# The last stage's fourth expert fetched by DMA instead of copied by VectorE

## Chip, cores and metric

One core of a Trainium2 chip. The metric is the device time of one launch in microseconds (us); the median of several runs is what is compared.

## What is computed

Four layers follow one another on 128 graphs of 64 nodes with 128 features (8192 tokens). The change touches the last, a mixture of eight experts with two chosen per graph. Cut to what matters:

```python
x = x + _L0_gnn_ref(layernorm(x), adj, ...)        # stage A
x = x + _L0_ffn_ref(layernorm(x), ...)             # stage B
x = x + _L1_gnn_ref(layernorm(x), adj, ...)        # stage C
x = x + _L1_ffn_ref(layernorm(x), ...)             # routing R, then stage D

def _L1_ffn_ref(x, Wr, br, W1, b1, W2, b2, gamma, beta):
    logits = mean(x, axis=1) @ Wr + br                 # one row a graph
    ...                                                # softmax, load scale, softmax
    top_w, top_i = top_k(rw_tok, 2); top_w = softmax(top_w)
    h = gelu(einsum('nd,edf->enf', xf, W1) + b1)       # 8 experts, 128 -> 256
    y = einsum('enf,efd->end', h, W2) + b2             # 256 -> 128
    out = sum over the two chosen experts of top_w * y
    return layer_norm(out + x, gamma, beta)
```

## The kernel before

The 8192 tokens lie in 64 tiles of 128 (two graphs each), in 16 groups of four tiles. Every engine runs a hand-written program of its own; semaphores tie them together. `over_groups` unrolls some groups at the start and end of a stage and loops over the others in pairs.

Stage D computes, of each tile, only the chosen experts: two graphs with two experts each, so four expert products a tile. All eight experts' weights lie in SBUF in WEXP, 256 KB an expert (128 partitions of 1024 fp16 values: W1 and W2, high and low halves). [...] The trace names slots 0 and 1 WEXP (they reuse its first pieces), slot 2 WORK, slot 3 SLOT. The numbers of the experts stand in IDX; an engine reads them into registers with TENSOR_LOAD (line 366).

For a tile n with place t in its group, the engines do this:

- SyncE (`d_body`, lines 430 to 440): at the start of a group it reads the group's expert numbers for places 0 to 2 of the four (`FETCHED = 3`), one TENSOR_LOAD each. Then, tile by tile, it waits until the slot is free (`D_y` of tile n-4: that tile's second product is done) and issues three DMAs, SBUF to SBUF, 256 KB each (line 436). Each issue has a register instruction ahead of it that forms the address. After the fourth tile it waits for an output group three groups back and stores it (line 440).
- VectorE (`d_copy`, line 1156) copies the fourth expert, for a tile two ahead of the one it works on, between weighing (`d_weigh`, line 1135) and the low half of the hidden values (`d_lo`, line 1142). It reads its expert numbers itself, two tiles at a time.
- TensorE (`d_hidden`, lines 1399 to 1413) waits for the fetches and the copy, then makes the hidden values: biases (line 1397) and 24 products of 64 columns. ScalarE applies GELU twice (lines 742, 744), VectorE forms the low half. TensorE's `d_out_product` makes y from them, and VectorE weighs y.
- TensorE's order per tile is `d_out_product(n-2)`, `d_hidden(n)`, `d_sum(n-3)`. So y of tile n comes after the hidden product of tile n+1.
- Per group, layer norm: statistics on VectorE, the root, gamma, beta and the sum on GpSimd, the shift on ScalarE.

Of the kernel before, what the change touches and what calls it, by code (L numbers as in the profile page):

```python
# [75 lines left out]
def behind(g, t, k):  # L76

    return g.plus((t - k) // PER), (t - k) % PER


def reached(eng, sem, count):

    if not isinstance(count, int) or count > 0:
        eng.wait_ge(sem, count)  # L84


def over_groups(eng, body, lead, tail):


    pairs = (GROUPS - lead - 1) // 2  # L90
    for n in range(lead):
        body(Group(0, n))
    with eng.Fori(0, pairs) as i:
        body(Group(i, lead))
        body(Group(i, lead + 1))
    for n in range(lead + 2 * pairs, GROUPS + tail):
        body(Group(0, n))


def build(nc, x_in, adj_in, eps_in, gw1_in, gb1_in, rms_in, gw2_in, gb2_in, fw1_in, fb1_in, wg_in,  # L100
# [7 lines left out]
    def sem(name):  # L108
        return ctx.enter_context(nc.semaphore(name))
# [22 lines left out]
    with ctx:  # L132
# [85 lines left out]
        a2 = Carve(WORK[:, 0:WORK_A])  # L218
# [47 lines left out]
        for k in ("C", "E"):  # L266
# [20 lines left out]
        SLOT = [v.rearrange("p (k w) -> p k w", k=2 * TOPK)  # L287
                for v in (WEXP[:, 0:4].rearrange("p a b -> p (a b)"), WEXP[:, 4:8].rearrange("p a b -> p (a b)"),
                          WORK[:, 0:2048].bitcast(F16), SLOT3[:].bitcast(F16))]
# [60 lines left out]
            "diagonal", "rows", "go")}  # L350
        fetched = [sem(f"D_fetched_{t}") for t in range(PER)]
        DD = {k: sem("D_" + k) for k in (
            "copied", "h", "hi", "lo",
            "y", "yw", "sum",
            "mv", "veps", "rstd", "nb", "norm",
            "gam", "xb", "out")}
# [2 lines left out]
        adj_view = adj_in.rearrange("(t two) n m -> two n t m", two=2)  # L359
        out_view = out.rearrange("(t two) n d -> (two n) t d", two=2)  # L360

        FETCHED = 3

        def experts_of(n, count, k, kind):

            return nc.values_load_multi_w_load_instructions(
                IDX[0:1, k, bass.ds(n, count)], engines=[kind],
                min_val=0, max_val=EXPERTS - 1, skip_runtime_bounds_check_because="stage R clamps them")[1]

        def expert_weights(e):  # L370
            return WEXP[:, bass.ds(e + L1_PIECE, 1), :].rearrange("p a b -> p (a b)")
# [8 lines left out]
        def _(sp):  # L380
# [49 lines left out]
            def d_body(g):  # L430
                if g.live():
                    experts = [experts_of(g.tile(0), PER, k, mybir.EngineType.SP) for k in range(FETCHED)]
                    for t in range(PER):
                        reached(sp, DD["y"], g.tile(t) - 3)
                        for k in range(FETCHED):
                            sp.dma_start(SLOT[t][:, k], expert_weights(experts[k][t])).then_inc(fetched[t], 16)
# [315 lines left out]
        def _(dve):  # L752
# [141 lines left out]
            g0 = Group(0, 0)  # L894
# [235 lines left out]
            def d_weigh(g, t):  # L1130
                n = g.tile(t)
                dve.wait_ge(DD["y"], n + 1)
                reached(dve, DD["sum"], n - 1)
                w = WTOP[:, bass.ds(n, 1), :].rearrange("p a (b e) -> p (a b) e", e=TOPK).unsqueeze(3).broadcast_to([P, 2, TOPK, NODES])
                nc.vector.tensor_tensor(D_WEIGHTED[t % 2].rearrange("p e b n -> p b e n"),  # L1135
                                        PS[:, 2 + t % 2, 0:2 * TOPK * NODES].rearrange("p (b e n) -> p b e n", b=2, e=TOPK), w, ALU.mult).then_inc(DD["yw"], 1)

            def d_lo(g, t):
                n = g.tile(t)
                dve.wait_ge(DD["hi"], n + 1)  # L1140
                reached(dve, DD["y"], n - 3)
                nc.vector.tensor_tensor(D_GL[t].rearrange("p a b c -> p (a b c)"), PS[:, 6 + t % 2, :],  # L1142
                                        D_GH[t].rearrange("p a b c -> p (a b c)"), ALU.subtract).then_inc(DD["lo"], 1)

            def d_stats(g):
                dve.wait_ge(DD["sum"], g.tile(PER))
                reached(dve, DD["norm"], g.n)
                statistics(lambda t: PS[:, 4 + g.parity, t * D:(t + 1) * D], NORM["D"]["st"], NORM["D"]["mv"], NORM["D"]["ve"], DD["mv"], DD["veps"], g.n + 1)

            def d_shift(g):  # L1150
                dve.wait_ge(DD["rstd"], g.n + 1)
                nc.vector.scalar_tensor_tensor(D_NB, NORM["D"]["mv"][:, :, 0], -1.0, NORM["D"]["rs"], ALU.mult, ALU.mult).then_inc(DD["nb"], 1)

            def d_copy(g, t, e):
                reached(dve, DD["y"], g.tile(t) - 3)
                nc.vector.tensor_copy(SLOT[t][:, FETCHED], expert_weights(e)).then_inc(DD["copied"], 1)

            def d_body(g):
                for t in range(PER):
                    g2, t2 = behind(g, t, 2)  # L1160
                    a2, ta2 = behind(g, t, -2)
                    if t % 2 == 0 and a2.live():
                        experts = experts_of(a2.tile(ta2), 2, FETCHED, mybir.EngineType.DVE)
                    if g2.live():
                        d_weigh(g2, t2)
                    if a2.live():
                        d_copy(a2, ta2, experts[t % 2])
                    if g.live():
                        d_lo(g, t)
                    if t == 3 and g.plus(-1).live():  # L1170
                        d_stats(g.plus(-1))
                    if t == 0 and g.plus(-2).live():
                        d_shift(g.plus(-2))

            for t, e in enumerate(experts_of(0, 2, FETCHED, mybir.EngineType.DVE)):
                d_copy(g0, t, e)
            over_groups(dve, d_body, 2, 2)


        @block.tensor  # L1180
        def _(pe):
            pe.wait_ge(const_done, 1)

            def product(dst, lhs, rhs, start=True, stop=True):

                nc.tensor.matmul(dst, lhs[0], rhs[0], start=start, stop=False)  # L1186
                nc.tensor.matmul(dst, lhs[0], rhs[1], start=False, stop=False)  # L1187
                return nc.tensor.matmul(dst, lhs[1], rhs[0], start=False, stop=stop)  # L1188
# [69 lines left out]
            g0 = Group(0, 0)  # L1258
# [135 lines left out]
            def biases(dst, n, at, start=True):  # L1394

                pick = CHOSEN[:, bass.ds(n, 1), :].rearrange("p a b -> p (a b)").unsqueeze(2).broadcast_to([P, 2 * TOPK, NODES])
                nc.tensor.matmul(dst, EBIAS[:, at:at + P], pick, start=start, stop=False)  # L1397

            def d_hidden(g, t):
                n = g.tile(t)  # L1400
                reached(pe, DD["hi"], n - 1)
                pe.wait_ge(fetched[t], (g.n + 1) * FETCHED * 16)
                pe.wait_ge(DD["copied"], n + 1)
                at = bass.ds(n, 1)
                for c in range(FCH):
                    biases(PS[:, t % 2, c * 2 * P:(c + 1) * 2 * P], n, c * P, start=(c == 0))
                for k in range(2 * TOPK):
                    graph = slice(k // TOPK * NODES, (k // TOPK + 1) * NODES)
                    x = (ADJH[:, at, graph].rearrange("p a b -> p (a b)"), ADJL[:, at, graph].rearrange("p a b -> p (a b)"))
                    for c in range(FCH):  # L1410
                        w = [SLOT[t][:, k, i + c * P:i + (c + 1) * P] for i in W1_AT]
                        last = product(PS[:, t % 2, (c * 2 * TOPK + k) * NODES:(c * 2 * TOPK + k + 1) * NODES], w, x, start=False, stop=(k == 2 * TOPK - 1 and c == FCH - 1))
                last.then_inc(DD["h"], 1)
# [24 lines left out]
            def d_body(g):  # L1438
                for t in range(PER):
                    g2, t2 = behind(g, t, 2)  # L1440
                    g3, t3 = behind(g, t, 3)
                    if g2.live():
                        d_out_product(g2, t2)
                    if g.live():
                        d_hidden(g, t)
                    if g3.live():
                        d_sum(g3, t3)
# [24 lines left out]
```

## Time and profile before

| what | value |
|---|---|
| median of 3 runs | 966.0 us (959.63, 966.0, 968.64) |
| the profiled execution's own time | 966.09 us |
| its span, first to last instruction | 964.3 us |
| TensorE busy | 861.8 us, 89% |
| VectorE busy | 740.6 us, 77% |
| ScalarE busy | 389.5 us, 40% |
| GpSimd busy | 253.7 us, 26% |
| mean granted TensorE clock | 0.951 |

The table covers all four stages; stage D takes the last fifth of the span, from about 760 us. The shares of busy time mix stages with different limits, so what counts here are the rows of that last stretch. SyncE has no busy time in such a table, since issuing a DMA isn't counted as busy; its rows are those marked SPq.

### The profile page before, as it was taken

The page shows a single profiled execution, that of the slowest core. Times are in us where ns is not written, and L with a number is a line of the kernel's source. Part 1 is how long each engine was busy: PE and PEld are TensorE (multiplying, and loading weights), DVE is VectorE, ACT ScalarE, POOL GpSimd, SP SyncE. Part 2 cuts the span into 40 slices and gives each one's busy share as a digit, 9 for nine tenths or more (in the row PEclk, how much of TensorE's full clock was granted, in tenths as well). Part 3 has the DMA queues.
Part 4 walks back from the last instruction along what each step waited for, and adds up shares of the span by engine and source line. Part 5 has one row for each costly group of instructions (what it writes and reads, how often), then busy time and mean ns, then how long its engine had stood idle before and what let it go on. Part 6 is the DMA issues. An engine that isn't in the chain of part 4 may idle for free. (4 is left out here: it accounts for less than half of the span.)

```text
span 964.3 us, 25261 instructions
## 1 busy us (share of the span) xinstructions
PE 861.8 (89%) x8460; PEld 524.2 (54%) x8460; DVE 740.6 (77%) x2566; ACT 389.5 (40%) x815; POOL 253.7 (26%) x273
## 2 busy tenths in 40 slices
PE   2899999996999999999999999999993388988883
PEld 1566666663444544444444444444441387878873
DVE  4788888866578888888889888888876456776763
ACT  2677777775212333123331232222301245545543
POOL 3565665651001010110101011010001004544444
PEclk9899999996999999999999999999995599999998
DMA  3811111000000000000000000000000367888872
GB/s 96 216 35 33 33 33 33 17 2 1 1 1 1 1 2 1 0 0 0 0 0 0 0 0 0 0 0 0 0 1 0 130 263 286 303 313 314 306 275 80
DMA packets 63156, 66.92 MB, mean 69 GB/s; under 512 B 13660, under 2 KB 38148, under 8 KB 63112
## 3 DMA queue, kind: packets, MB, share of 16 engines
q1 hardware_dynamic: 62144, 65.55, 19.5%
q10 hardware_dynamic: 968, 0.79, 0.2%
q8 instruction: 26, 0.43, 0.2%
q14 instruction: 18, 0.15, 0.0%
HBM read 11.80 MB, written 4.19 MB: 17 GB/s over the span
## 5 line engine op out<-in xcount | busy, mean ns | idle before, releaser
L1303 PE MATMUL PS<-WEXP,WORK 128*128 128x512 f16 x1536 | 348.3, 384 | 0.0
L474 POOL TENSOR_TENSOR WORK<-WORK,NEGH 128x4 f32<-128x4 f32 (+1 forms) x144 | 115.2, 803 | 608.8 <-DVE WORK L803 533.5
L1303 PEld LDWEIGHTS PS<-WEXP,WORK 128*128 128x128 f16 x1536 | 146.4, 99 | 198.1 <-issue 35.1
L665 ACT ACTIVATE WORK<-PS,FB 128x512 f32<-128x512 f32 x64 | 43.4, 678 | 155.0 <-PE PS L1188 155.0
L966 DVE SCALAR_TENSOR_TENSOR WORK<-PS,WORK 128x128 f32<-128x128 f32 x384 | 104.6, 342 | 0.0
L808 DVE TENSOR_SCALAR WORK<-X,WORK 128x128 f32 (+1 forms) x256 | 71.8, 344 | 3.2 <-POOL WORK L474 3.0
L742 ACT ACTIVATE PS<-PS 128x512 f32<-128x512 f32 x64 | 37.7, 589 | 90.2 <-PE PS L1188 90.2
L1142 DVE TENSOR_TENSOR WORK<-PS,WORK 128x512 f16<-128x512 f32 x64 | 44.0, 688 | 39.1 <-ACT WORK L744 38.7
L1397 PE MATMUL PS<-CHOSEN,EBIAS 128*128 (+1 forms) x192 | 43.4, 281 | 29.6 <-DMA WEXP<-WEXP 20.0
L797 DVE BATCH_NORM_STATS2 WORK<-X 128x6 f32 (+1 forms) x256 | 55.4, 279 | 12.3 <-DMA WORK<-adj 10.8
L966 DVE SCALAR_TENSOR_TENSOR WORK<-PS,WORK,X 128x128 f32<-128x128 f32 x64 | 22.5, 351 | 49.9 <-PE PS L1303 48.9
L626 ACT ACTIVATE WORK<-PS 128x512 f16<-128x512 f32 x64 | 38.2, 597 | 50.9 <-PE PS L1188 50.3
L873 DVE TENSOR_TENSOR WORK<-PS,WORK 128x512 f16<-128x512 f32 x64 | 44.0, 688 | 11.2 <-ACT WORK L636 11.2
L684 ACT ACTIVATE WORK<-PS,WORK 128x128 f16<-128x128 f32 x64 | 18.2, 367 | 80.3 <-PE PS L1188 80.3
L858 DVE SCALAR_TENSOR_TENSOR WORK<-PS,WORK,RMSW 128x512 f32<-128x512 f32 x64 | 47.6, 743 | 0.7 <-POOL WORK L474 0.7
L916 DVE TENSOR_TENSOR WORK<-WORK 128x512 f16<-128x512 f32 x64 | 42.8, 686 | 6.1 <-ACT WORK L668 5.2
L1186 PE MATMUL PS<-GW2H,WORK 128*128 128x128 f16 x256 | 47.3, 223 | 0.0
L1188 PE MATMUL PS<-GW2H,WORK 128*128 128x128 f16 x256 | 46.7, 220 | 0.0
L1187 PE MATMUL PS<-GW2L,WORK 128*128 128x128 f16 x256 | 46.7, 220 | 0.0
L1135 DVE TENSOR_TENSOR WORK<-PS,WTOP 128x256 f32<-128x256 f32 x64 | 26.8, 419 | 25.3 <-issue 16.4
L1245 PE MATMUL PS<-IDENT,WORK 128*128 128x128 f32 x256 | 39.4, 277 | 2.9 <-ACT WORK L644 2.4
L668 ACT ACTIVATE WORK<-WORK 128x512 f16<-128x512 f32 x64 | 40.4, 631 | 3.0
(240 smaller groups left out, 2277.4 us busy)
## 6 DMA issues: line engine op xcount, KB each, us to landing
WEXP<-WEXP SPq DMA_DIRECT2D x96, 256.0 KB, 2.3
WORK<-WEXP SPq DMA_DIRECT2D x48, 256.0 KB, 2.3
SLOT<-WEXP SPq DMA_DIRECT2D x48, 256.0 KB, 2.3
X<-x SPq DMA_DIRECT2D x16, 256.0 KB, 2.8
out<-WORK SPq DMA_DIRECT2D x16, 256.0 KB, 2.4
WORK<-adj SPq DMA_DIRECT2D x32, 64.0 KB, 2.6
XN<-L_ffn_Wd SPq DMA_DIRECT2D x4, 512.0 KB, 6.4
XN<-L_ffn_W SPq DMA_DIRECT2D x1, 1024.0 KB, 7.5
```

The costliest lines, as they stand in the source:

```text
L474: nc.gpsimd.tensor_tensor(dst, src, NEGH[:, 0:k], ALU.pow).then_inc(s_out, 1)
L665: nc.scalar.activation(B_H[:, c], PS[:, 5 + c % 2, :], ACT.Gelu, bias=FB1[:, c:c + 1], scale=UNSCALE).then_inc(B["gelu"], 1)
L797: nc.vector.bn_stats(st[:, t], tiles(t))
L808: last = nc.vector.tensor_scalar(dst(t), tiles(t), mv[:, t, 0:1], rs[:, t:t + 1], ALU.subtract, ALU.mult)
L858: nc.vector.scalar_tensor_tensor(A_H[t1], PS[:, 2 + t1 % 2, :], A_RS[t1 % 2][:, 0:1], RMSW[:], ALU.mult, ALU.mult).then_inc(A["norm"], 1)
L873: nc.vector.tensor_tensor(A_HL[t2 % 2], PS[:, 4 + t2 % 2, :].rearrange("p (a b) -> p a b", b=P), A_HH[t2 % 2], ALU.subtract).then_inc(A["h ...
L966: ins = nc.vector.scalar_tensor_tensor(sum_e, y, gate, x_tile(g)(t) if e == 0 else sum_e, ALU.mult, ALU.add)
L1142: nc.vector.tensor_tensor(D_GL[t].rearrange("p a b c -> p (a b c)"), PS[:, 6 + t % 2, :], D_GH[t].rearrange("p a b c -> p (a b c)"), ALU.s ...
L1186: nc.tensor.matmul(dst, lhs[0], rhs[0], start=start, stop=False)
L1187: nc.tensor.matmul(dst, lhs[0], rhs[1], start=False, stop=False)
L1188: return nc.tensor.matmul(dst, lhs[1], rhs[0], start=False, stop=stop)
L1303: last = nc.tensor.matmul(y[k], lhs[:, c, s], WEXP[:, 2 * c + k, w * PIECE:(w + 1) * PIECE], start=False, stop=(c == CH - 1 and lhs is hl))
```

## The change

SyncE fetches all four experts of a tile: `FETCHED` becomes 4, so it reads four rows of numbers a group and issues four DMAs a tile. VectorE's copies, their TENSOR_LOADs and the semaphore `copied` go, and TensorE waits for the fetches alone, 64 semaphore counts a group instead of 48.

```diff
         DD = {k: sem("D_" + k) for k in (
-            "copied", "h", "hi", "lo",
+            "h", "hi", "lo",
...
-        FETCHED = 3
+        FETCHED = 4
...
-            def d_copy(g, t, e):
-                reached(dve, DD["y"], g.tile(t) - 3)
-                nc.vector.tensor_copy(SLOT[t][:, FETCHED], expert_weights(e)).then_inc(DD["copied"], 1)
-
             def d_body(g):
                 for t in range(PER):
                     g2, t2 = behind(g, t, 2)
-                    a2, ta2 = behind(g, t, -2)
-                    if t % 2 == 0 and a2.live():
-                        experts = experts_of(a2.tile(ta2), 2, FETCHED, mybir.EngineType.DVE)
                     if g2.live():
                         d_weigh(g2, t2)
-                    if a2.live():
-                        d_copy(a2, ta2, experts[t % 2])
                     if g.live():
                         d_lo(g, t)
...
-            for t, e in enumerate(experts_of(0, 2, FETCHED, mybir.EngineType.DVE)):
-                d_copy(g0, t, e)
             over_groups(dve, d_body, 2, 2)
...
                 pe.wait_ge(fetched[t], (g.n + 1) * FETCHED * 16)
-                pe.wait_ge(DD["copied"], n + 1)
```

On SyncE, in the loop of stage D, the last tile of a group and the turn to the next group stand like this before. The rows named ISA form an address (or hold a wait), and the name in brackets is the semaphore waited for.

```order
L436 ISA [waits D_y]
L436 DMA SLOT3<-WEXP 128x1024
...
L439 REGISTER_ALU
L440 ISA [waits D_out]
L440 DMA out<-WORK 128x4x128
L366 ISA
L366 TENSOR_LOAD IDX
...
L84 REGISTER_ALU
L436 ISA [waits D_y]
```

The same tile and the turn before it in the changed kernel:

```order
L366 ISA
L366 TENSOR_LOAD IDX
L84 REGISTER_ALU
L436 ISA [waits D_y]
...
L436 DMA SLOT3<-WEXP 128x1024
L436 ISA
L436 DMA SLOT3<-WEXP 128x1024
L436 ISA
L436 DMA SLOT3<-WEXP 128x1024
L436 ISA
L436 DMA SLOT3<-WEXP 128x1024
L439 REGISTER_ALU
```

Between two waits for `D_y` there were three pairs of address and DMA, and there are now four; between the store and the next group's first wait there were three TENSOR_LOADs, and there are four.

On VectorE, one tile in the loop, as a piece of the difference:

```order
 L1135 ISA [waits D_sum,D_y]
 L1135 TENSOR_TENSOR WORK<-PS,WTOP 128x2x2x64
-L1156 ISA [waits D_y]
-L1156 COPY SLOT3<-WEXP 128x1024
 L1140 REGISTER_ALU
 L84 REGISTER_ALU [waits D_hi]
 L1142 TENSOR_TENSOR WORK<-PS,WORK 128x512 [waits D_y]
-L366 ISA
-L366 TENSOR_LOAD IDX
```

The copy stood between weighing and the low half of the next tile; these two now follow each other.

## Rows read from the trace of the kernel before

**Rows 1.** Nine groups of stage D: busy us of each engine, clock, DMA share, GB/s

```profile
core 0: us, PE busy (x) PEld busy (x) DVE busy (x) ACT busy (x) POOL busy (x), PEclk, DMA share, GB/s
807.95:907.92 99.97, 87.56 (x2076) 83.84 (x2073) 71.02 (x199) 51.58 (x109) 45.09 (x37) 1.00 0.82 307
```

**Rows 2.** SyncE's timeline, one group: start, us, line, issue, count

```profile
838.94 0.39 SPq L440 DMA_DIRECT2D out<-WORK  x1
841.33 3.86 SPq L436 DMA_DIRECT2D WEXP<-WEXP  x6
845.40 1.80 SPq L436 DMA_DIRECT2D WORK<-WEXP  x3
847.87 1.79 SPq L436 DMA_DIRECT2D SLOT<-WEXP  x3
849.92 0.38 SPq L440 DMA_DIRECT2D out<-WORK  x1
852.52 1.86 SPq L436 DMA_DIRECT2D WEXP<-WEXP  x3
```

**Rows 3.** SyncE's waits, the same nine groups: us in total, times, longest

```profile
SPq L436 <- PE PS L1188: 4.1, 9, 0.5
```

**Rows 4.** SyncE's waits over the whole stage

```profile
SPq L436 <- PE PS L1188: 14.3, 17, 3.7
```

**Rows 5.** TensorE's waits at the hidden product's biases, the nine groups

```profile
PE PS L1397 <- DMA WEXP<-WEXP: 10.9, 8, 1.7
```

**Rows 6.** The fetches' issues, whole stage: ns min/median/max; us from issue to landing

```profile
L436 SPq DMA_DIRECT2D WEXP<-WEXP x96: 506/512/1402, 761.3 to 936.4; - x96
L436 SPq DMA_DIRECT2D WORK<-WEXP x48: 492/508/1091, 765.3 to 938.4; - x48
L436 SPq DMA_DIRECT2D SLOT<-WEXP x48: 485/502/1359, 767.3 to 941.1; - x48
...
DMA to landing us min/median/max: 2.2/2.3/4.5
```

**Rows 7.** SyncE's timeline, the first group of stage D

```profile
761.30 3.90 SPq L436 DMA_DIRECT2D WEXP<-WEXP  x6
```

**Rows 8.** SyncE's register loads of expert numbers: ns min/median/max

```profile
L366 SPq TENSOR_LOAD <-IDX x48: 293/482/653, 759.9 to 932.7; - x48
```

**Rows 9.** VectorE in stage D, groups by line: busy us, mean ns, idle before

```profile
L1142 DVE TENSOR_TENSOR WORK<-PS,WORK 128x512 f16<-128x512 f32 x62 | 42.6, 688 | 35.2 <-ACT WORK L744 34.8
L1156 DVE COPY WEXP<-WEXP 128x1024 f16 x32 | 26.8, 839 | 1.0 <-DVE WTOP L1125 1.0
...
L1156 DVE COPY WORK<-WEXP 128x1024 f16 x16 | 6.7, 418 | 0.2
L1156 DVE COPY SLOT<-WEXP 128x1024 f16 x16 | 6.7, 417 | 0.0
```

**Rows 10.** ScalarE in the nine groups, columns as in the group above

```profile
L744 ACT ACTIVATE WORK<-PS 128x512 f16<-128x512 f32 x37 | 22.2, 599 | 0.0
L742 ACT ACTIVATE PS<-PS 128x512 f32<-128x512 f32 x36 | 21.3, 591 | 47.8 <-PE PS L1188 47.8
```

**Rows 11.** Two stretches of one group, columns as in the first group of rows

```profile
841.33:842.33 1.00, 1.00 (x33) 0.97 (x29) 1.00 (x2) 0.00 (x0) 0.83 (x2) 1.00 0.00 0
842.83:848.83 6.00, 4.55 (x114) 4.35 (x112) 4.51 (x17) 1.86 (x5) 2.57 (x3) 1.00 0.97 374
```

**Rows 12.** The same nine groups: DMA packets, MB, share of the 16 engines

```profile
q1 hardware_dynamic: 20344, 30.71, 81.7%
```

**Rows 13.** SyncE's timeline, the last fetches of the stage

```profile
939.51 2.13 SPq L436 DMA_DIRECT2D SLOT<-WEXP  x3
```

**Rows 14.** An idle stretch of TensorE and the one after it, columns as above

```profile
921.36:924.65 3.29, 0.00 (x0) 0.00 (x0) 2.20 (x11) 0.00 (x0) 1.58 (x2) 1.00 0.86 325
924.65:928.05 3.40, 3.35 (x39) 3.14 (x40) 0.76 (x2) 1.08 (x2) 0.00 (x0) 0.50 0.59 221
```

## The prediction

> **What bounds the kernel now.** I first read the stretch of stage D by windows, then the waits there, and last SyncE's own timeline, because a DMA issue is not counted as busy and SyncE is in no busy table. Nine groups in the steady part take 99.97 us, 11.11 us a group [rows 1]. In them TensorE is busy 87.56 / 9 = 9.73 us a group, VectorE 7.89, ScalarE 5.73, and the DMA engines 82% of the time: no engine fills its stretch. What TensorE waits for is the landing of fetches, eight of nine times those into the WEXP slots, that is at the first tile of a group [rows 5]. So the question is why fetches start no earlier, and that is read from SyncE. In one group [rows 2] its first issue is at 841.33 and the next group's first at 852.52, 11.19 us later. Six issues take 3.86 us and three take 1.80; with 0.51 us for one issue [rows 6] that is a step of (1.80 - 0.51) / 2 = 0.65 us from issue to issue. From the end of the third tile's issues (847.20) to the fourth tile's first there is 0.67 us, most of it a wait. The store is issued at 849.92, and then 2.2 us pass to the next fetch: three register loads and the loop's branch. SyncE's waits for a free slot come to 4.1 us in these nine groups, 0.46 a group [rows 3], and to 14.3 us in the whole stage [rows 4]. So of 11.11 us SyncE works through instructions for about 10.65: **SyncE's issuing bounds the stage**, with almost no room.
>
> Is the 0.65 us a cost of the instruction, or does it show that the DMA engines push back? The stage's first issues meet idle DMA queues and have the same step, (3.90 - 0.51) / 5 = 0.68 us [rows 7]; so do those after the pause at 841.33 to 842.33, in which nothing moved [rows 11]. The shortest issue is 0.485 us, whatever the queue [rows 6]. I take it as SyncE's own price.
>
> **The change, part by part.** All sums are against the profiled execution, 966.09 us (span 964.3), which is 0.1 us from the median of the runs.
>
> *Added: 64 issues on SyncE*, 16 groups with four more each, address instruction included, at 0.65 us: 64 x 0.65 = **41.7 us**. Nothing hides them, since SyncE does one thing at a time and is the engine that the others wait for. Bounds: 0.64 to 0.68 us a step, 41 to 43.5.
>
> *Added: 16 register loads on SyncE*, one a group. A load takes 0.29 to 0.65 us, median 0.48 [rows 8], and the later ones of a turn are the shorter; with its address step I take 0.45, so 16 x 0.45 = **7.2 us**, bounds 5 to 10.
>
> *Removed: SyncE's waits for a free slot*, 14.3 us [rows 4]. Slot t is free when y of tile n-4 is done. Call s(n) the first issue of tile n. With four fetches the last is issued at s + 3 x 0.65 = 1.95 us and lands 2.3 us later [rows 6]. TensorE makes y(n) after the hidden product of n+1, and a tile's whole work on TensorE is 9.73 / 4 = 2.43 us [rows 1], so y(n) is done by about s(n+1) + 1.95 + 2.3 + 2.43 = s(n+1) + 6.7. SyncE comes back to that slot three tiles after s(n+1), and a tile now takes 4 x 0.65 + 0.1 = 2.7 us, so at s(n+1) + 8.1 or, with the turn of a group between, some 3.7 us later still. It finds the slot free with 1.4 us or more to spare. Before, the same sum gives y at 1.3 + 2.3 + 2.43 = 6.0 against 3 x 2.05 = 6.15: no slack, which is why small waits stand in every group. GELU and the low half (0.59 + 0.60 + 0.69 = 1.88 us, [rows 9, 10]) fit beside the hidden product of the next tile, now 2.7 us later. I let all of the waits go: **-14.3 us**; if the late landings (up to 4.5 us [rows 6]) still reach SyncE, some 3 us stay.
>
> *Removed: 64 copies on VectorE*, 26.8 + 6.7 + 6.7 = 40.2 us of its busy time, and its register loads [rows 9]. VectorE's low halves mostly waited for ScalarE (34.8 of their 35.2 us of idle time), so a freed VectorE waits longer for the same thing. At most this brings y earlier, and SyncE will no longer wait for y. **0 us.** TensorE's wait for the copies goes with them; no row shows TensorE held by a copy: 0.
>
> *The ends.* The stage's first issue moves by one load (in the 7.2). The last fetch's landing was late before, in a busy queue; its first issue of three is at 939.51, they take 2.13 us where three usually take 1.8 [rows 13]. The layer norm after it is unchanged. I take **-1 us**.
>
> Sum: 41.7 + 7.2 - 14.3 - 1 = +33.6, so 966.1 + 33.6 = 999.7. From the other side: 16 x 15 steps of 0.65 plus 0.15 a group for tile turns give 158.4; the turns, from a group's last issue to the next group's first, take about 3.3 us now (849.15 to 852.52 [rows 2]) and 0.45 more with the fourth load, so 15 x 3.75 = 56.3, less about 0.65 in each of the three that have no store, gives 54.3; from 761.6 the last issue starts at 974.3, against 941.1 before [rows 13], 33 us later, so some 998. I take **999 us**. A steady group should then take 9.9 + 3.75 = 13.65 us instead of 11.11.
>
> **The skill, weighed.** The trace shows issue and transfer at the same price: 0.65 us a step, and a transfer keeps the DMA engines busy for 0.70 us: the 30.71 MB of those groups are 117 transfers of 0.262 MB, in 0.817 x 99.97 us [rows 1, 12]. The Trainium skill, DMA: Bandwidth & Descriptors, section Issuing engines are not separate DMA queues, says the opposite of an issue's weight: all queues end on the same 16 DMA engines, and the time a sequencer needs to start a DMA is usually small beside the DMA. By that, the DMA engines and not SyncE would set the pace, which is the first rival below.
>
> **The rivals.**
>
> *The DMA engines bind, issues hide behind them.* Then a group takes 17 transfers x 0.70 = 11.9 us, 0.8 more than now, so 16 x 0.8 = +13: **979 us**. For it: the share is 0.97 while SyncE issues [rows 11]. Against: the same step stands with idle queues [rows 7, 11], and the turn leaves the DMA engines without work. 4%.
>
> *TensorE's clock falls at each turn.* The turn from the last tile's landing to the next group's first will be 3 x 0.65 + 3.75 = 5.7 us, with 2.43 us of work in it: about 3.2 us idle. In the trace TensorE stood still for 3.29 us and the next 3.40 us had the granted clock at 0.50, its lower level of 1.2 GHz [rows 14]. Half speed for 3.4 us puts TensorE 1.7 us behind; against the slack of 1.4 us little of it reaches SyncE (0.3 x 15 = 5 us), but if nothing of it is absorbed, 15 turns cost 25 us: **1024 us**. Between these I leave 6% beyond my range.
>
> *Faster: the copies were on the path.* If the low halves held y back, and SyncE could issue four fetches in the time it has, up to half of the copies' 40.2 us comes back: **946 us**. It decides at the issue's price: 15 steps and a turn of 3.75 us fit into 11.11 us only under (11.11 - 3.75) / 15 = 0.49 us a step, less than the median issue alone takes [rows 6]. 3%.
>
> *No change*, if the loads and issues overlap with what SyncE waits for: only 14.3 us of waits are there to take 48.9 us of work. About **966 us**, 2%.
>
> **How the numbers follow.** SyncE-bound as summed: 85%, with 992 to 1010 as its own span (loads at 5 or 10 us, waits kept or gone, half-clock stretches up to 6 us, and a median that moves with the chip by some 4 us as its runs do). The range of 988 to 1012 takes in these ends; below it lie the first, third and fourth rival, above it the clock. Within 1% of the time before is about what a measurement of this kernel can't tell from no change; slower by over 1% has my case, the clock, and the first rival: 0.95. Same 0.02, faster 0.03.
>
> **What would show it.** In the changed kernel's trace: issues still 0.65 us apart, four a tile; a steady group 13.6 to 13.8 us; SyncE's waits for slots near 0 (under 4 us); TensorE's waits for fetches far longer, its busy time unchanged and so its idle time in the stage up by about 33 us; VectorE's busy time down by 40 us with no gain; a DMA share near (17 x 0.70) / 13.65 = 0.87. I am wrong if issues come closer together than 0.6 us, if SyncE still waits much for y, or if the granted clock is at its lower level for long in this stage.

## The result, and the profile after

| | median of runs, us | lowest to highest |
|---|---|---|
| before | 965.85 (4 runs) | 959.63 to 968.64 |
| changed | 1010.3 (4 runs) | 1009.03 to 1011.1 |

The changed kernel takes 1.0468 times as long, 95% interval 1.0416 to 1.0521. Its profiled execution took 1009.5 us (span 1007.8), 43.4 more than that of before. A slot, below, is one of four places in SBUF, `SLOT[t]`, in which the four experts of a tile are brought together.

SyncE's timeline of one steady group in the changed kernel, which answers to [rows 2]:

```profile
929.24 0.38 SPq L440 DMA_DIRECT2D out<-WORK  x1
932.09 5.17 SPq L436 DMA_DIRECT2D WEXP<-WEXP  x8
937.46 2.46 SPq L436 DMA_DIRECT2D WORK<-WEXP  x4
940.06 2.47 SPq L436 DMA_DIRECT2D SLOT<-WEXP  x4
942.81 0.39 SPq L440 DMA_DIRECT2D out<-WORK  x1
945.59 5.20 SPq L436 DMA_DIRECT2D WEXP<-WEXP  x8
```

From 932.09 to 945.59 a group takes 13.50 us. Four issues take 2.46 us, a step of (2.46 - 0.51) / 3 = 0.65 us, unchanged. No gap is left between the tiles: SyncE works through its list without a wait. From the end of the store's issue to the next fetch it is 2.39 us at 942.81 and 2.47 at 929.24, where it was 2.0 to 2.2: the fourth load adds about 0.3.

The stretch of three such groups, in the columns of [rows 1]:

```profile
904.99:945.59 40.60, 30.20 (x688) 28.08 (x685) 16.80 (x54) 17.21 (x36) 14.19 (x12) 1.00 0.87 329
```

TensorE is busy 10.07 us of 13.53, VectorE 5.60, which was 7.89 before in a shorter group. The DMA engines' share is 0.87.

SyncE's waits over the whole stage, as [rows 4], then by part: the first four groups, the four from 834 us, the five from 892 us (no row: no wait), the last two:

```profile
SPq L436 <- PE PS L1177: 10.2, 8, 2.1
```

```profile
SPq L436 <- PE PS L1177: 5.3, 3, 2.1
```

```profile
SPq L436 <- PE PS L1177: 3.0, 4, 1.2
```

```profile
SPq L436 <- PE PS L1177: 1.8, 1, 1.8
```

The waits, 14.3 us before, are 10.2 now: they shrank, but did not go. TensorE's own waits for fetches into the slots named WEXP, 20.0 us over the stage before, and VectorE's idle time before its low half, as in [rows 9], show that both have far more time than they need:

```profile
PE PS L1386 <- DMA WEXP<-WEXP: 51.7, 24, 6.2
```

```profile
L1142 DVE TENSOR_TENSOR WORK<-PS,WORK 128x512 f16<-128x512 f32 x63 | 43.6, 691 | 133.9 <-ACT WORK L744 133.9
```

VectorE's idle time before the low half rose from 35.2 to 133.9 us, all of it spent waiting for ScalarE: taking 40 us of copies off VectorE bought nothing.

The register loads, as [rows 8], and the times from a fetch's issue to its landing, for 820 to 956 us (the loop) and for 761 to 820 us (code that is written out):

```profile
L366 SPq TENSOR_LOAD <-IDX x64: 293/299/658, 760.3 to 974.2; - x64
```

```profile
DMA to landing us min/median/max: 2.2/2.3/2.4
```

```profile
DMA to landing us min/median/max: 2.3/2.8/4.6
```

In the loop every fetch lands 2.2 to 2.4 us after its issue begins, so the DMA engines carry the added fetch without delay.

Where the 43.4 us of the profiled executions are: 64 issues at 0.65 us, +41.6; the fourth load, 16 at about 0.3 us, +5; the waits, 10.2 - 14.3 = -4.1; the end, from the end of the last fetch's issue to the end of the span, 1007.8 - 985.6 = 22.2 us against 964.3 - 941.6 = 22.7, -0.5. Sum 42.0; of the remaining 1.4 us some 0.4 is a later start of the stage (761.98 instead of 761.30, of which the first load is 0.3), and where the rest lies stays open.

### The profile page after: what moved, and what is told of

Same layout as the page of the kernel before. It is cut to its first block and busy times, and to the rows that moved or that the text cites. A ratio compares the mean times of both kernels' runs of the same rounds, so it can differ in the third digit from the quotient of the medians.

```text
span 1007.8 us, 25145 instructions
## 1 busy us (share of the span) xinstructions
PE 876.2 (87%) x8460; PEld 534.8 (53%) x8460; DVE 705.8 (70%) x2501; ACT 389.8 (39%) x815; POOL 250.8 (25%) x273
## 5 line engine op out<-in xcount | busy, mean ns | idle before, releaser
L665 ACT ACTIVATE WORK<-PS,FB 128x512 f32<-128x512 f32 x64 | 43.4, 678 | 155.0 <-PE PS L1177 155.0
L1386 PE MATMUL PS<-CHOSEN,EBIAS 128*128 (+1 forms) x192 | 45.6, 294 | 58.8 <-DMA WEXP<-WEXP 51.7
L797 DVE BATCH_NORM_STATS2 WORK<-X 128x6 f32 (+1 forms) x256 | 55.4, 278 | 13.6 <-DMA WORK<-adj 11.1
L1386 PEld LDWEIGHTS PS<-CHOSEN,EBIAS 128*128 128x128 f16 x192 | 14.8, 103 | 64.9 <-issue 61.0
L549 POOL TENSOR_TENSOR WORK<-WORK,GAMMA 128x512 f32<-128x512 f32 x16 | 20.3, 1268 | 100.5 <-ACT WORK L732 100.5
```

Of the source, the lines that this page charges most:

```text
L797: nc.vector.bn_stats(st[:, t], tiles(t))
```

## Experiments

Each comparison is with runs of the kernel before on the same chip.

**The issue without its bytes.** The changed kernel; from the second group on the fourth fetch is issued as before, but brings 1/8 of the columns, so the result is not the layer's:

```diff
-    sp.dma_start(SLOT[t][:, k], expert_weights(experts[k][t])).then_inc(fetched[t], 16)
+    w = D if k == 3 and not (isinstance(g.n, int) and g.n == 0) else 2 * PIECE
+    sp.dma_start(SLOT[t][:, k, 0:w], expert_weights(experts[k][t])[:, 0:w]).then_inc(fetched[t], 16)
```

> The changed kernel, but from the second group on the fourth fetch moves only 128 of its 1024 columns (the fourth expert's remaining weights in a slot are stale, so its result is not the layer's). The count of issues, register loads and waits on SyncE is that of the changed kernel, the bytes are near those of the kernel before. If SyncE's issuing is the price: issues still 0.65 us apart, a steady group 13.5 us, about 1005 to 1010 us. If the added bytes in the DMA engines are the price: the time falls back to 965 to 980 us.

Measured: 1003.31 us, 1.0406 of before (1.0374 to 1.0439). Two turns of its SyncE timeline and a stretch of its loop by windows, in which the clock and the DMA share stand last but two and last but one:

```profile
867.63 0.38 SPq L441 DMA_DIRECT2D out<-WORK  x1
870.44 5.17 SPq L437 DMA_DIRECT2D WEXP<-WEXP  x8
...
881.15 0.39 SPq L441 DMA_DIRECT2D out<-WORK  x1
883.69 5.19 SPq L437 DMA_DIRECT2D WEXP<-WEXP  x8
```

```profile
820.00:880.00 60.00, 47.64 (x1028) 44.84 (x1029) 25.68 (x85) 25.54 (x55) 20.12 (x17) 0.94 0.72 267
```

The DMA share falls to 0.72, below that of the kernel before, and the group still takes 13.25 us (870.44 to 883.69); the groups beside it take 13.52 and 13.55. Some 38.7 of the 44 us stay without the bytes: the price is the issue, with its load. The time is 1.7 us below the range expected for this case. The effect of the bytes, some 6 us, is not clear of noise, since the intervals of the two ratios overlap; SyncE's waits in this run were 4.0 us instead of 10.2.

**The bytes without SyncE's issue.** SyncE issues three fetches a tile again, and ScalarE the fourth, right behind a tile's two GELUs:

```diff
+            def d_fetch(g, t, e):
+                reached(act, DD["y"], g.tile(t) - 3)
+                act.dma_start(SLOT[t][:, 3], expert_weights(e)).then_inc(fetched[t], 16)
...
+                    if t % 2 == 0 and a2.live():
+                        experts = experts_of(a2.tile(ta2), 2, 3, mybir.EngineType.Activation)
...
+                    if a2.live():
+                        d_fetch(a2, ta2, experts[t % 2])
```

> The changed kernel, but the fourth fetch of a tile is issued by ScalarE two tiles ahead, with its own register loads, and SyncE issues three as before. The bytes are those of the changed kernel, SyncE's work is that of the kernel before. If SyncE's issuing is the price: SyncE needs 10.7 us a group again, and the DMA engines, with 17 transfers of 0.70 us = 11.9 us a group, become the bound: 970 to 985 us. If the added bytes are the price: still 1000 us or more.

Measured: 990.96 us, 1.0266 of before (1.0223 to 1.0308): 18 of the 44 us come back, and the time is 6 us above the expected range. Two stretches of its trace, three groups each, show where they go:

```profile
810.45:846.92 36.47, 31.27 (x721) 29.27 (x720) 16.81 (x55) 18.09 (x38) 15.35 (x14) 1.00 0.98 369
860.59:901.40 40.81, 33.55 (x684) 31.55 (x680) 16.46 (x54) 17.27 (x36) 14.06 (x13) 0.87 0.86 324
```

In the first a group takes 12.16 us and the DMA engines are full, 0.98: that is the bound expected. In the second it takes 13.60 us, the DMA engines have time to spare, and the mean granted clock is 0.87: TensorE runs part of each group at its lower level of 1.2 GHz. SyncE waits for a slot 2.5 us a group there:

```profile
SPq L436 <- PE PS L1188: 7.5, 3, 2.6
```

The Trainium skill, DMA: Bandwidth & Descriptors, section Issuing engines are not separate DMA queues, states that a second issuing engine saves sequencer time alone, as all queues end on the same DMA engines. The trace agrees: what is saved is SyncE's time, and at 0.98 the DMA engines are the next bound. Its remark that this time is usually small beside the DMA does not hold here, where the step from one issue to the next is 0.65 us and one transfer keeps the DMA engines busy for 0.70.

**TensorE kept busy in the pause.** In the changed kernel, and in the one just shown, 24 small matmuls ahead of each group's first hidden product:

```diff
+                    if t == 0 and g2.live() and g.live():
+                        reached(pe, DD["hi"], g.tile(t) - 1)
+                        for _ in range(24):
+                            nc.tensor.matmul(PS[:, 0, 0:P], IDENT16[:], IDENT16[:], start=True, stop=True)
```

Why this was tried: the changed kernel's trace has a pause of 2.9 us there in eight of the ten groups from 820 to 959 us, and in four of these, from 834 us on, the clock fell behind it. One of them, a stretch with the pause and the next:

```profile
849.76:853.17 3.41, 0.46 (x13) 0.31 (x9) 2.43 (x11) 0.00 (x0) 1.55 (x2) 1.00 1.00 389
853.18:856.59 3.41, 3.41 (x45) 3.26 (x44) 0.51 (x1) 1.08 (x2) 0.00 (x0) 0.50 1.02 396
```

TensorE did 0.46 us of work in the first, and had the granted clock 0.50 in the second, in which it got through 45 matmuls.

> The changed kernel with 24 small matmuls on TensorE, of no use to the result, ahead of each group's first hidden product, where TensorE stands idle for some 2.9 us. If the waits of SyncE in the middle of the stage (3.0 us in four groups) come from the clock that falls after that idle stretch: the granted clock stays at its upper level in the loop, these waits go, 1004 to 1008 us. If they come from landings or from the order of the products: no change or slower by what the added matmuls take, 1009 to 1014 us.

Measured: 1004.79 us, 1.0419 of before (1.0395 to 1.0443). Two stretches of the changed kernel, the stage's start and part of its loop:

```profile
761.00:820.00 59.00, 41.08 (x798) 38.81 (x799) 17.18 (x47) 19.99 (x39) 7.14 (x7) 0.77 0.76 290
820.00:880.00 60.00, 46.95 (x989) 44.10 (x985) 25.56 (x84) 24.07 (x51) 22.14 (x19) 0.91 0.82 311
```

The same stretches with the fill, and SyncE's waits over the whole stage:

```profile
761.00:820.00 59.00, 42.27 (x895) 39.07 (x894) 18.65 (x52) 20.36 (x39) 10.29 (x9) 0.87 0.77 292
820.00:880.00 60.00, 50.99 (x1123) 47.61 (x1120) 25.18 (x84) 24.58 (x52) 20.68 (x18) 1.00 0.87 330
```

```profile
SPq L436 <- PE PS L1177: 1.4, 2, 0.8
```

The clock stays at its upper level (2.4 GHz, 1.00) in the loop and rises at the start; the waits fall from 10.2 to 1.4 us, those at the stage's start too. More work on TensorE makes the kernel 4 to 5 us shorter (40.4 us above before on its chip, against 44.4). By the medians alone that is not clear of noise, as the two intervals overlap; in the traces the four groups of 14.1 to 14.6 us from 834 us are gone, and every group from 819 to 941 us takes 13.5 to 13.7. The time falls by less than the waits. Some 1.2 us of the difference is a later start of the stage (763.20 instead of 761.98); the rest stays open.

> The kernel in which ScalarE issues the fourth fetch, with the same 24 matmuls ahead of each group's first hidden product. Without them seven groups had the lower clock once each and took 13.6 us, the groups before took 12.2. If the clock is what held them: 12.0 to 12.3 us in every group of the loop, 972 to 982 us. If the DMA engines' traffic held them: 985 to 993 us, as without the fill.

Measured: 979.4 us, 1.0155 of before (1.0132 to 1.0177), about 11 us under the kernel without the fill. Three of its groups:

```profile
838.42:874.70 36.28, 33.20 (x761) 31.63 (x758) 16.29 (x55) 17.29 (x36) 14.14 (x13) 1.00 0.97 368
```

A group takes 12.09 us at clock 1.00 and DMA share 0.97. This is the first rival's world, with issues hidden and the DMA engines as the bound. Its price is near, 15 us over before where 13 were put down; that both come to 979 us is in part luck. The run also says that fetching all four experts is slower than before even with the issue's price paid elsewhere.

**No copy, no fourth fetch.** The kernel before, with VectorE's copies left out after the first group, its loads for them and TensorE's wait for them too; the result is not the layer's:

```diff
...
-                    if a2.live():
+                    if a2.live() and isinstance(a2.n, int) and a2.n == 0:
                         d_copy(a2, ta2, experts[t % 2])
...
```

> The kernel before, three fetches by SyncE, with VectorE's copy left out after the first group (the fourth expert's weights in a slot are stale, so its result is not the layer's). It takes the copies away without adding an issue. If the copies lay beside other work: 962 to 968 us, no change. If they held the low halves and so y: 940 to 955 us, and the change's gain was hidden under the added issues.

Measured: 961.71 us, 0.9981 of before (0.9962 to 1.0000): 0 to 3.7 us are gained, no more. Its SyncE timeline, first tiles of successive groups:

```profile
871.16 4.00 SPq L436 DMA_DIRECT2D WEXP<-WEXP  x6
...
882.02 3.88 SPq L436 DMA_DIRECT2D WEXP<-WEXP  x6
...
893.10 4.01 SPq L436 DMA_DIRECT2D WEXP<-WEXP  x6
```

A group takes 10.97 us against 11.11 before: SyncE's list sets it, with or without copies.

**More code read once.** The first experiments left open why landings are late at the stage's ends. TensorE's program of the stage, written out for eight groups:

```diff
-            over_groups(pe, d_body, 2, 1)
+            over_groups(pe, d_body, 8, 1)
```

> The changed kernel with TensorE's program of this stage written out for the first eight groups instead of two, so that more of its code is read only once. If the late landings at the stage's ends (up to 4.6 us, against at most 2.4 in the loop) come from instruction fetches through the same DMA engines: they go on to about the eighth group, with more bytes in the instruction queues, and SyncE's waits grow by 2 to 6 us: 1011 to 1017 us. If they come from the stage's start itself: landings and time as in the changed kernel, 1009 to 1011 us.

Measured: 1022.03 us, 1.0596 of before (1.0569 to 1.0623), beyond what was expected. From 820 to 890 us, where the changed kernel has no bytes in the queues that bring instructions and no landing over 2.4 us, this one has:

```profile
q8 instruction: 9, 0.15, 1.0%
```

```profile
DMA to landing us min/median/max: 2.3/2.8/4.6
```

```profile
869.56 4.07 SPq L436 DMA_DIRECT2D SLOT<-WEXP  x4
...
876.77 5.54 SPq L436 DMA_DIRECT2D WEXP<-WEXP  x8
882.52 2.46 SPq L436 DMA_DIRECT2D WORK<-WEXP  x4
886.64 4.08 SPq L436 DMA_DIRECT2D SLOT<-WEXP  x4
```

Late landings go where the instruction fetches go: in the four groups from 910 to 966 us, which have no such packets, the median landing is 2.3 us again. Beside the instruction fetches SyncE's issues are longer too: four of them take 4.07 us instead of 2.46. The expected range counted waits alone. In the profiled execution, the fastest of the six with 1016.5 us, the waits grew from 10.2 to 12.7 us, and the longer issues came on top. The clock fell in some of these groups as well, so the time is not the price of the late landings alone.

**The other way: fewer issues on SyncE.** The kernel before with its copies, SyncE issuing two fetches and ScalarE the third (edit as in the second experiment, for place 2 instead of 3):

> The kernel before with VectorE's copy, but of the three fetches of a tile SyncE issues two and ScalarE one. Bytes by DMA are those of the kernel before. If SyncE's issuing bounds the kernel before as well: SyncE needs about 12 x 0.65 - 4 x 0.65 less, some 7.7 us a group, and TensorE with 9.73 us becomes the bound, 10.2 to 10.6 us a group: 945 to 957 us. If the DMA engines or the landings bound it: no change, 962 to 970 us.

Measured: 955.12 us, 0.9909 of before (0.9875 to 0.9944), the fastest kernel here. Five groups of its SyncE timeline, first and last, and SyncE's waits for slots in ten groups:

```profile
849.03 2.65 SPq L436 DMA_DIRECT2D WEXP<-WEXP  x4
...
900.39 2.57 SPq L436 DMA_DIRECT2D WEXP<-WEXP  x4
```

```profile
SPq L436 <- PE PS L1199: 24.1, 19, 2.0
```

```profile
849.71:889.85 40.14, 37.38 (x887) 35.85 (x884) 28.36 (x87) 22.07 (x47) 18.93 (x16) 1.00 0.90 337
```

A group takes 51.36 / 5 = 10.27 us. SyncE now waits 2.4 us a group for TensorE, and TensorE is busy 93% of the stretch, so the bound has moved to TensorE as far as these shares tell. That SyncE's issuing bound the kernel before is shown by this run: the copies and the bytes stayed as they were, and a third of SyncE's issues and loads went to ScalarE.

## Why the prediction was right, and where it was short

The direction and the main mechanism hold: the time lies in the range (988 to 1012), near its upper end and 11 us above the point of 999, and most of these 11 us are one term.

- *SyncE's issuing bounds the stage*: shown. Moving one issue a tile to ScalarE makes the kernel before faster by 9 us; adding one without its bytes makes it slower by 39.
- *64 issues at 0.65 us, 41.7 us*: shown, the step is the same to 0.01 us.
- *16 loads, 7.2 us*: about 5; the later loads of a turn take 0.3 us. A steady group took 13.50 to 13.6 us where 13.65 was forecast.
- *The copies, 0 us*: nearly. Without them the kernel before gains 0 to 3.7 us.
- *SyncE's waits, -14.3 us*: this is the term that was mis-sized. It measured -4.1: 10.2 us of waits stayed, where under 4 were forecast. The sum for the slack describes a steady group, but of the 14.3 us only 4.1 lay in the nine steady groups [rows 3, 4]; nearly all of the rest lay in the first and last groups, for which the sum was not worked out. The slack of 1.4 us a tile was there in steady groups, which waited not at all from 892 to 958 us. It was not there where the clock fell: the prediction priced that against the slack at 0.3 us a turn and put the rest in a rival, while four such turns cost 3.0 us, 0.75 each. The first groups lost 5.3 us and the last two 1.8, where the prediction allowed 3 us in all. With TensorE kept busy in the pause these waits shrink to 1.4 us and the time to 1004.8, while the clock rises from 0.77 to 0.87 at the start and from 0.91 to 1.00 in the loop, so the clock is behind most of them.
- *The end, -1 us*: -0.5.
- *The clock as a rival, 1024 us if nothing is absorbed*: the mechanism is real, in some turns alone. What decides in which turn the clock falls was not settled: from 905 to 946 us the same pause of 2.9 us passed three times without a fall.
- *The other signs*: the step, four issues a tile and the DMA share of 0.87 came as forecast. TensorE's busy time, forecast as unchanged, grew by 14 us (861.8 to 876.2) with as many matmuls, at a mean granted clock of 0.939 instead of 0.951. VectorE's fell by 35 us (740.6 to 705.8) where 40 were forecast.

What remains open is how far late landings alone, without the clock's fall, hold SyncE at the stage's ends; the fill left them late (up to 4.6 us) while nearly all of the waits there went, which suggests that it is little.

## What to carry to other kernels

A DMA's issue is work on the engine that issues it, and no table of busy time shows it: count the issues of a loop, multiply by the step between two of them in a timeline, and compare with the loop's period before moving a copy to DMA. If a sequencer is full, give issues to an engine with idle time, and then look at the DMA engines' share, which is the next bound. TensorE, when it is made to wait, may lose its clock as well, so a stall on it can cost more than its length.

## What the runs showed of the hardware

- An SBUF to SBUF fetch of 256 KB costs SyncE 0.65 us to issue, its address instruction included, and as much when it moves one column in eight.
- Packets that bring instructions pass through the same DMA engines (1.0% of their time in the stretch shown): beside them landings rose from at most 2.4 to as much as 4.6 us, and four issues from 2.46 to 4.07 us.
- TensorE's granted clock fell to 0.50 after pauses of 2.9 us in some groups and not in others; 24 matmuls of no use in each pause kept it at 1.00 in the loop, with 4 to 5 us less in one kernel (medians not clear of noise) and about 11 us less in another.
